# Two grouped convolutions in 27 tile groups instead of 30, with 32-row tiles, a column-tiled last mix, and x moved in 16 transfers

## The diff under test

In both convolutions the sequence of tiles is rewritten. Phase 0 takes its two whole blocks first, phase 1 its middle block; then half-height tiles of phases 1 and 2 run side by side, then 32-row tiles of all four phases, then half-height tiles again, then the remaining whole blocks of phases 2 and 3. Four 32-row tiles of different rows stand in one group. The banks now finish in the order 0, 1, 2, 3, and the other engines take them in that order. The last mix writes four 32-column tiles instead of one 128-column matmul. The rows of the first convolution's input are ordered by phase and then channel, as the second's were, and `move_x` makes a transfer for each phase and group (16 of 64 KB a sample) instead of each pair of phases and group (8 of 128 KB).

```diff
@@ -30,10 +30,9 @@
 TINY = 2.0 ** -60
 ATT_UP = 2.0 ** 10
 XB = 4
-MOVES = 2 * G
+MOVES = PH * G
 HALF_ROWS = P // 2
-PAIRS = ((0, 2), (1, 3))
-ORDER = (0, 2, 1, 3)
+ORDER = ((0, 1, 2, 3), (0, 1, 2, 3))
 TERMS = 4
 HALF_COLUMNS = 16
...
@@ -210,6 +209,7 @@
         split = [sem(f"split{k}") for k in range(3)]
         y_ready = sem("y_ready")
         y_stored = [sem(f"y_stored{s}") for s in range(2)]
+        halves_done = [sem(f"halves_done{l}") for l in range(2)]
         dve_step = sem("dve_step")
 
         def steps_of(i):
...
@@ -233,9 +233,10 @@
                     sp.wait_ge(product[0], PH * (b - 1))
                 for ph in range(2):
                     sp.wait_ge(x_split, PH * b + 2 * ph + 2)
-                    for g in range(G):
-                        sp.dma_start(conv0_in[s][64 * ph:64 * (ph + 1), g, :, 1:N + 1],
-                                     x_half[s][CG * g:CG * (g + 1), 2 * ph:2 * ph + 2]).then_inc(x_moved[s], 16)
+                    for p in range(2 * ph, 2 * ph + 2):
+                        for g in range(G):
+                            sp.dma_start(conv0_in[s][CG * p:CG * (p + 1), g, :, 1:N + 1],
+                                         x_half[s][CG * g:CG * (g + 1), p]).then_inc(x_moved[s], 16)
 
             def store(b):
                 sp.wait_ge(y_ready, PH * (b + 1))
...
@@ -369,7 +370,7 @@
                         act.wait_ge(bias3_ready, 1)
                     for place in range(PH):
                         output(m1, place)
-                for place, q in enumerate(ORDER):
+                for place, q in enumerate(ORDER[1]):
                     if c1 is not None:
                         evacuate(2, c1, place, mix1_in[:, q, HI, :], CONV[q])
                     if i + 2 < NB:
...
@@ -580,7 +581,7 @@
                         lower(1, m0, h, lambda half: conv1_in[:, h, half, 1:N + 1], MIX[h])
                         if h == 0:
                             pad(m0)
-                for place, q in enumerate(ORDER):
+                for place, q in enumerate(ORDER[0]):
                     if c0 is not None:
                         lower(0, c0, place, lambda half: mix0_in[:, q, half, :], CONV[q])
                     if i + 1 < NB:
...
@@ -604,41 +605,67 @@
                     pe.wait_ge(x_moved[b % 2], 16 * MOVES * (b // 2 + 1))
                 else:
                     pe.wait_ge(split[1], G * (b + 1))
-                for early, late in PAIRS:
-                    free(ORDER.index(early))
-                    free(ORDER.index(late))
-
-                    for n, (w, x) in enumerate(PASSES):
-                        for g in range(G):
-                            for q, m, row in ((early, 2, 0), (late, 0, HALF_ROWS)):
-                                rows = slice(row, row + HALF_ROWS)
-                                nc.tensor.matmul(CONV[q][CG * g:CG * (g + 1), :],
-                                                 toep_half[l][rows, w, g, m, CG * q:CG * (q + 1)],
-                                                 of[rows, g, x, m:m + N], start=n == 0, stop=False,
-                                                 tile_position=(row, CG * g))
-                    for q, reach in ((early, (0, 1)), (late, (1, 2))):
-                        for m in reach:
-                            for w, x in PASSES:
-                                for g in range(G):
-                                    last = nc.tensor.matmul(CONV[q][CG * g:CG * (g + 1), :],
-                                                            toep_half[l][:, w, g, m, CG * q:CG * (q + 1)],
-                                                            of[:, g, x, m:m + N], start=False,
-                                                            stop=m == reach[1] and (w, x) == PASSES[-1],
-                                                            tile_position=(0, CG * g))
+                def whole(q, reach, start, stop):
+
+                    for m in reach:
+                        for n, (w, x) in enumerate(PASSES):
+                            for g in range(G):
+                                last = nc.tensor.matmul(CONV[q][CG * g:CG * (g + 1), :],
+                                                        toep_half[l][:, w, g, m, CG * q:CG * (q + 1)], of[:, g, x, m:m + N],
+                                                        start=start and m == reach[0] and n == 0,
+                                                        stop=stop and m == reach[-1] and n == len(PASSES) - 1,
+                                                        tile_position=(0, CG * g))
+                    if stop:
                         last.then_inc(product[2 * l], 1)
 
+                def part(n, g, q, m, row, rows, start, stop):
+
+                    w, x = PASSES[n]
+                    at = slice(row, row + rows)
+                    final = stop and n == len(PASSES) - 1
+                    last = nc.tensor.matmul(CONV[q][CG * g:CG * (g + 1), :], toep_half[l][at, w, g, m, CG * q:CG * (q + 1)],
+                                            of[at, g, x, m:m + N], start=start and n == 0, stop=final, tile_position=(row, CG * g))
+                    if final and g == G - 1:
+                        last.then_inc(product[2 * l], 1)
+                    return last
+
+                free(0)
+                whole(0, (0, 1), True, False)
+                free(1)
+                whole(1, (1,), True, False)
+                free(2)
+                for n in range(len(PASSES)):
+                    for g in range(G):
+                        part(n, g, 1, 2, 0, HALF_ROWS, False, False)
+                        last = part(n, g, 2, 0, HALF_ROWS, HALF_ROWS, True, False)
+                last.then_inc(halves_done[l], 1)
+                free(3)
+                for n in range(len(PASSES)):
+                    for g in range(G):
+                        part(n, g, 0, 2, 0, CG, False, True)
+                        part(n, g, 1, 0, CG, CG, False, False)
+                        part(n, g, 2, 2, 2 * CG, CG, False, False)
+                        part(n, g, 3, 0, 3 * CG, CG, True, False)
+                pe.wait_ge(halves_done[l], b + 1)
+                for n in range(len(PASSES)):
+                    for g in range(G):
+                        part(n, g, 2, 2, 0, HALF_ROWS, False, False)
+                        part(n, g, 1, 0, HALF_ROWS, HALF_ROWS, False, True)
+                whole(2, (1,), False, True)
+                whole(3, (1, 2), False, True)
+
             def conv0_free(b):
-                def free(place):
+                def free(q):
                     if b >= 2:
-                        pe.wait_ge(split[2], PH * (b - 2) + place + 1)
+                        pe.wait_ge(split[2], PH * (b - 2) + ORDER[1].index(q) + 1)
                 return free
 
             def conv1_free(b):
-                def free(place):
+                def free(q):
                     if b + 1 < NB:
-                        pe.wait_ge(split[0], PH * (b + 1) + place + 1)
+                        pe.wait_ge(split[0], PH * (b + 1) + ORDER[0].index(q) + 1)
                     else:
-                        pe.wait_ge(split[2], PH * (b - 1) + place + 1)
+                        pe.wait_ge(split[2], PH * (b - 1) + ORDER[1].index(q) + 1)
                 return free
 
             def mix0(b):
...
@@ -654,15 +681,17 @@
                     last.then_inc(product[1], 1)
 
             def mix1(b):
-                for place, q in enumerate(ORDER):
+                for place, q in enumerate(ORDER[1]):
                     pe.wait_ge(split[2], PH * b + place + 1)
                     if b + 1 < NB:
                         pe.wait_ge(split[1], G * (b + 1) + place + 1)
                     else:
                         pe.wait_ge(y_ready, PH * (b - 1) + place + 1)
                     for n, (w, x) in enumerate(PASSES):
-                        last = nc.tensor.matmul(MIX[place][:], mats[1][:, b, w, :], mix1_in[:, q, x, :], start=n == 0,
-                                                stop=n == len(PASSES) - 1)
+                        for g in range(G):
+                            cols = slice(CG * g, CG * (g + 1))
+                            last = nc.tensor.matmul(MIX[place][cols, :], mats[1][:, b, w, cols], mix1_in[:, q, x, :],
+                                                    start=n == 0, stop=n == len(PASSES) - 1, tile_position=(0, CG * g))
                     last.then_inc(product[3], 1)
 
             def sum_toep(l):
...
@@ -804,8 +833,7 @@
     return t.reshape(P, G, REACH, P)
 
 
-ROWS = ([(2 * ph + pl, c) for ph in range(2) for c in range(CG) for pl in range(2)],
-        [(p, c) for p in range(PH) for c in range(CG)])
+ROWS = [[(p, c) for p in range(PH) for c in range(CG)]] * 2
 
 
 def kernel(**inputs):
```

More of the change, by code:

```diff
@@ L311, in output @@
             def output(b, place):
-                q = ORDER[place]
+                q = ORDER[1][place]
                 act.wait_ge(product[3], PH * b + place + 1)
```

## What the kernel has to compute

```python
def conv_layer(x, c, weight, c_weight, bias):      # weight 128 x 32 x 9, 4 groups of 32 channels
    out = lax.conv_general_dilated(x, weight, window_strides=(1,), padding=[(4, 4)],
                                   dimension_numbers=('NCH', 'OIH', 'NCH'), feature_group_count=4)
    return out + (c @ c_weight.T)[:, :, None] + bias[None, :, None]

def mix_layer(x, c, W0, b0, W1, b1, W2, b2, weight, bias_k):
    h = gelu(c @ W0 + b0); h = gelu(h @ W1 + b1)
    att = softmax(h @ W2 + b2, axis=-1)            # 32 x 8
    agg_w = einsum('bk,koi->boi', att, weight[..., 0])
    return einsum('boi,bih->boh', agg_w, x) + (att @ bias_k)[:, :, None]

x = x + conv_layer(x, ...)     # L0
x = x + mix_layer(x, ...)      # L1
x = x + conv_layer(x, ...)     # L2
x = x + mix_layer(x, ...)      # L3
```

## Where the time went without the edit

| what | value |
|---|---|
| time, median of 3 runs | 717.01 us (716.84 to 718.47) |
| profiled execution, its own time | 717.08 us |
| its span in the profile | 715.2 us |
| TensorE busy (matmul) | 657.1 us, 92% |
| ScalarE busy | 532.4 us, 74% |
| VectorE busy | 526.0 us, 74% |
| mean granted TensorE clock | 0.990 |
| chain that ended last | PE 89%, DVE 6%, ACT 2%, DMA 1% |
| whole convolution tiles (L623), 6144 | 361.2 us busy |
| half-height convolution tiles (L615), 3072 | 109.5 us busy |
| mix 0 (L651), 1536, and mix 1 (L664), 384 | 88.4 and 88.5 us busy |
| moves of x (L237), 256 of 128 KB | 3.6 us from issue to landing |

### Its profile

How to read it: one execution, slowest core, us unless ns; L and a number is a source line. 1 busy time by engine, 2 the same in 40 slices (tenths; PEclk the granted TensorE clock), 3 DMA queues, 4 the chain that set the end, 5 groups by cost and what they waited for, 6 DMA issues and landing times.

```text
span 715.2 us, 25539 instructions
## 1 busy us (share of the span) xinstructions
PE 657.1 (92%) x11524; PEld 287.7 (40%) x11524; DVE 526.0 (74%) x845; ACT 532.4 (74%) x673; POOL 18.1 (3%) x66
## 2 busy tenths in 40 slices
PE   3346669999999999999999999999999999999996
PEld 2116224444444444444444444444444444444442
DVE  5862786777778888777777777788887787786641
ACT  3433446888888888888888888888888887888666
POOL 0000000000000000000000000000000000000000
PEclk9999979999999999999999999999999999999998
DMA  8576450666655655555566666555556555444412
GB/s 336 175 103 102 96 135 10 179 178 179 176 143 143 175 139 162 167 173 159 172 177 178 179 179 172 139 153 159 145 170 173 165 167 166 120 119 121 120 61 118
DMA packets 48764, 108.77 MB, mean 152 GB/s; under 512 B 5520, under 2 KB 38544, under 8 KB 40464
## 3 DMA queue, kind: packets, MB, share of 16 engines
q1 hardware_dynamic: 48656, 107.14, 53.7%
HBM read 37.92 MB, written 33.55 MB: 100 GB/s over the span
## 4 chain that ended last, share of the span: by engine, by line
PE 89%; DVE 6%; ACT 2%; DMA 1%; issue 0%; SPq 0%; ACTq 0%; DVEq 0%
PE bank L623 49%; PE bank L615 14%; PE bank L664 12%; PE bank L651 11%; DVE x_half L405 1%; DVE mats L467 1%; PE bank L712 1%; DMA x_in<-in_x 1%; DVE x_max L389 1%; DMA conv_in<-x_half 1%; ACT y_out L316 0%; PE bank L689 0%; DVE mix_in L412 0%; PE bank L760 0%; SPq L237 0%
## 5 line engine op out<-in xcount | busy, mean ns | idle before, releaser
L623 PE MATMUL bank<-conv_in,toep_half 128*32 128x512 f16 x6144 | 361.2, 384 | 0.0
L412 DVE SCALAR_TENSOR_TENSOR mix_in<-bank,mix_in 128x512 f16<-128x512 f32 x256 | 176.4, 690 | 116.0 <-ACT mix_in L309 115.1
L309 ACT ACTIVATE mix_in<-bank 128x512 f16<-128x512 f32 x256 | 162.1, 633 | 131.5 <-PE bank L623 130.5
L623 PEld LDWEIGHTS bank<-conv_in,toep_half 128*32 128x32 f16 x6144 | 156.9, 97 | 196.0 <-issue 60.5
L296 ACT ACTIVATE x_half<-x_in,scale 128x512 f16<-128x512 f32 x128 | 178.6, 1403 | 3.4 <-DVE scale L400 2.7
L405 DVE SCALAR_TENSOR_TENSOR x_half<-x_in,scale,x_half 128x512 f16<-128x512 f32 x128 | 157.2, 1229 | 0.1
L316 ACT ACTIVATE y_out<-bank,bias,y_scale 128x512 f32<-128x512 f32 x128 | 151.7, 1374 | 4.7 <-PE bank L664 0.2
L615 PE MATMUL bank<-conv_in,toep_half 64*32 64x512 f16 x3072 | 109.5, 383 | 7.2 <-DMA conv_in<-x_half 3.9
L412 DVE SCALAR_TENSOR_TENSOR conv_in<-bank,conv_in 128x512 f16<-128x512 f32 x128 | 82.5, 687 | 30.4 <-ACT conv_in L309 30.4
L651 PE MATMUL bank<-mix_in,mats 128*32 128x512 f16 x1536 | 88.4, 379 | 1.8 <-DVE mix_in L412 1.8
L664 PE MATMUL bank<-mix_in,mats 128*128 128x512 f16 x384 | 88.5, 380 | 0.0
(11 more groups left out here) (122 smaller groups left out, 130.5 us busy)
## 6 DMA issues: line engine op xcount, KB each, us to landing
x_in<-in_x SPq DMA_DIRECT2D x32, 1024.0 KB, 8.7
conv_in<-x_half SPq DMA_DIRECT2D x256, 128.0 KB, 3.6
out<-y_out SPq DMA_DIRECT2D x32, 1024.0 KB, 5.6
toep<-in_toep SPq DMA_DIRECT2D x2, 768.0 KB, 8.6
experts<-in_experts SPq DMA_DIRECT2D x2, 512.0 KB, 10.9
expert_rows<-in_expert_rows SPq DMA_DIRECT2D x2, 512.0 KB, 11.4
y_out<-rows_high SPq DMA_DIRECT2D x16, 64.0 KB
y_out<-rows_low SPq DMA_DIRECT2D x16, 64.0 KB
```

The lines of the kernel that those rows point to most:

```text
L309: nc.scalar.activation(dst, bank[:], ACT.Copy, scale=DOWN).then_inc(high[k], 1)
L412: nc.vector.scalar_tensor_tensor(half(LO), bank[:], DOWN, half(HI), ALU.mult, ALU.subtract).then_inc(split[k], 1)
L623: last = nc.tensor.matmul(CONV[q][CG * g:CG * (g + 1), :], toep_half[l][:, w, g, m, CG * q:CG * (q + 1)], of[:, g, x, m:m + N], start=Fals ...
```

## Expected

Bound: the loop from first convolution through sixteen SP-queue moves to the next, 7.7 + 15 x 0.65 + 3.7 = 21.2 us, likeliest period 21.0. 29 periods with 1.75 us more give +51, first samples +3, tail -2: 769 us, range 742 to 788.

## On the chip

Run time went up by 14.0%.

| what | before | changed |
|---|---|---|
| time, median | 716.92 us | 823.94 us |
| ratio, 95% interval | | 1.1403 (1.1382 to 1.1424) |
| profiled execution, its own time | 717.08 us | 828.42 us |
| its span | 715.2 us | 826.4 us |
| TensorE busy | 657.1 us, 92% | 662.5 us, 80% |

The changed kernel is 14% slower.

The account below looks back on a forecast made before the run.

Parts of the forecast that it names:

- The step that failed: From a first convolution's start to the first issue of a move on the SP queue: claimed 7.7 us.
- the forecast sum: First convolution's start to the last move's landing: 7.7 + 15 x 0.65 + 3.7, claimed 21.2 us; likeliest period 21.0.
- The 3.7 us: First convolution on TensorE: its first bank complete 3.7 us after the start, after fifteen groups, instead of 2.1 after nine.
- The 4.05 us: From the first bank's product over ScalarE and VectorE to the SP queue's first move issue: claimed 4.05 us.
- 15 x 0.65: SP queue, first to last issue of sixteen moves, about 0.65 us each: last issue at S + 17.5.
- The landing: From the last move's issue on the SP queue until its data has landed: claimed 3.7 us.
- TensorE's own sum: TensorE's work with 27 groups: 6.5 us a convolution instead of 6.98, about 18.15 us a sample.
- at 0.4 us each: Rival on the SP queue: half-size issues take 0.4 us, last move lands by S + 16.5, 682 us; faster given 0.08.
- 682 us: Whole kernel if TensorE alone stays the bound, needing about 18.15 us a sample.

## Review

### Why it was forecast too low

The prediction had the direction and the mechanism right and the size wrong: it said 769 us, at most 788, and the kernel takes 818 us (824 in the median).

**The main cause.** The moves of x are issued one after another by the SP queue, mostly 0.60 us each whether they carry 64 or 128 KB, and the first convolution of the next sample waits for the last. Sixteen issues take 11.7 us a sample where eight took 6.5. With the changed kernel put back to 8 transfers and nothing else, the time was 719 us instead of 818: the eight extra issues make up 98 of the 101 us. The old kernel with 16 transfers took 747, so they cost 30 us there.

**Why the same issues cost 30 us in one kernel and 98 in the other.** Before, 5.5 us lay between the end of the last issue and the start that needed it, about 3 of them for the landing; the slack of 2.5 us was eaten first. The new order of the groups uses it up as well: the first convolution hands its first bank over after 15 groups, not 9, 3.8 us after its start instead of 2.1, and VectorE makes the low parts of x between those banks. Waiting for the moves, TensorE also came back with a fallen clock in 15 of 26 samples, and its first bank then took 5.4 us. The first issue came 9.5 us after the start, not 7.3; in the old kernel with 16 transfers it came after 7.0, and these 2.5 us are nearly all of what parts the periods of the two kernels with 16 transfers (22.95 and 20.13 us). In the changed kernel the period became 9.5 + 11.7 + 1.7 = 22.95 us against 19.27; thirty samples of 3.68 are 110 us, and the two profiled executions differ by 111. When VectorE made the low parts before these banks, with the 16 transfers unchanged, the time fell from 818 to 760 us. When the first convolution alone went back to its 30 groups, it fell to 778.

**The step that failed** is the time from the start S of a first convolution to the first issue of a move, put at 7.7 us: 3.7 until the first bank is complete, and 4.05 over ScalarE and VectorE until the first issue. The measured mean is 9.5, which alone makes the period 1.8 us longer than the forecast sum. Of these, 1.1 us are in the first term and 0.6 in the second (ScalarE took the first bank after 4.8 us on the mean, and the first issue followed 4.65 later). The first was missed, the second misread.

- The 3.7 us were taken at full clock. A forecast that has TensorE idle for 3 us a sample must ask what clock it comes back with. In 15 of 26 samples the granted clock was at its lower level for part of that block, and the first bank took 5.4 us or more instead of 3.8. Twelve filler matmuls before the wait kept the clock at 1.00; then the first bank came after 3.8 us in all samples and the first issue after 8.3 on the mean: more than half of the 1.8 us were the clock. Of the whole time the filler gave back less, 5 us (18 between the two profiled executions), with longer issues and a start that it sometimes held up itself.
- The 4.05 us were read in the startup of the kernel before, from the take of a bank at 79.08 to an issue at 83.13. In that trace these are the third bank and the fifth move. The first bank was taken at 75.07 and the first move issued at 79.46, 4.39 us later (timelines of ScalarE, 70 to 90 us, and of the SP queue, 60 to 100 us):

```profile
75.07 0.60 ACT L309 ACTIVATE mix_in<-bank 128x512 f16<-128x512 f32 x1 [13.93 <-PE bank L623]
...
79.08 0.60 ACT L309 ACTIVATE mix_in<-bank 128x512 f16<-128x512 f32 x1 [1.59 <-PE bank L623]
```

```profile
79.46 6.23 SPq L237 DMA_DIRECT2D conv_in<-x_half  x8
```

In the loop this distance was 5.0 us on the mean in the kernel before and 4.65 in the changed one. The kernel before could have shown it: in the steady stretch a first convolution started at 406.91 and its first move was issued at 414.24, which is 7.33 us and not the 2.1 + 4.05 = 6.15 of the forecast's terms. With 1.6 us more for the later bank that is 8.9 us, an estimate from the old kernel's rows alone and much nearer to the 9.5.

A second chain leads to the moves as well, from the second convolution's first bank over four high parts on ScalarE and the mix's banks. In the changed kernel it hardly shows; with the first convolution put back it is the one that counts in the stretch looked at, and the kernel still took 778 us, 32 more than the old one with 16 moves.

**Two terms off against each other.** "15 x 0.65" for the issues: they measured 11.7 us to the end of the last one instead of 10.4 (16 x 0.65), since one to three in each sample take 1.0 to 1.9 us. Before, eight had taken 5.88 and 6.69 us in two samples, 6.46 on the mean, and the smallest was taken. The landing was put at 3.7 us, that of a 128 KB move; 64 KB land in 2.1, or 1.7 us from the end of the issue to the next start, not 3.05. The two misses are some 1.3 us each and leave the sum as it was: that part came out by luck.

**What held.** TensorE's own sum: 6.4 us a convolution against a forecast of 6.5, though a group of 32-row tiles took 0.283 us, not 0.26. And that 64 KB issues are not cheaper for the queue than 128 KB ones: at 0.4 us each, the forecast said, the kernel would have been faster.

**What would not have held.** The prediction said that with TensorE alone as the bound the time would be 682 us. With 8 moves and all of TensorE's change the time was 719 us, no better than before, although TensorE was busy for only 18.3 us a sample. Of 22.5 us idle in 480, 12.8 were for the moves, and 8.5 had no releaser in the trace; before, both were zero in the same stretch. With the new second convolution and last mix alone 7 us were gained (710). Which order of ScalarE's and VectorE's work would let the rest through is open: an earlier scale made it slower (730 us), and with 8 moves no other was tried. What makes the gaps without a releaser is open too. The Trainium skill, in "TensorEngine Tiling (Array Packing)", PSUM Bottleneck, warns that after a faster TensorE the evacuation of PSUM may become the limit; with 8 moves and all of TensorE's change ScalarE was busy for 417 of 480 us, which fits, but doesn't show that it was the limit.

### What to carry to other kernels

Count transfers, not bytes, when a queue issues them in series and someone waits for the last: here each cost the queue 0.60 us, and 0.73 on the mean of sixteen. When a change reorders the work of the engine that sets the time, follow when each buffer is handed over, not only how long the block takes: three groups fewer, with the first bank 1.6 us later, gained nothing with 8 moves, and with 16 the new kernel was 71 us slower than the old one with 16. And once a forecast makes the busy engine wait, price the loop by the slowest of all chains that feed it, with its clock fallen, and by distances read in the steady stretch and not in the startup.

### What was not expected of the hardware

- An issue on the SP queue takes 0.60 us for most moves of 64 KB and of 128 KB alike, but some take 1.0 to 1.9 us in the middle of a row of issues that wait for nothing: between 180 and 780 us 49 of 421 moves of the changed kernel took over 0.8 us, and 16 of 208 of the kernel before. The trace names no cause.
- A move of 64 KB within the chip's SBUF landed 2.1 us after its issue, one of 128 KB after 3.6. The Trainium skill, in "DMA: Bandwidth & Descriptors", Anatomy of one DMA, gives a fixed part of about 2.0 us for a transfer issued from another engine, by another path. The smaller move here is near it, the larger one is not.
- TensorE had gaps without a releaser of up to 2.6 us in the changed kernel (8.3 us in 480), which the old one, with 348 matmuls a sample instead of 432, did not have. No run shows their cause.
- After waits of 3 to 4 us TensorE's granted clock was at its lower level in most samples, but not in all: 0.66 over the first 5 us behind a wait of 4.00 us, 1.00 behind one of 3.66 us.
